# Middle stage rearranged between two streams: paired GpSimd work, fused sum and extreme, paired scores in the local attention

### What does this kernel compute?

```python
# L0, global attention: 8 heads of 128
attn_pos = relative_shift(einsum('bnqd,nkd->bnqk', Q + rel_pos_bias, rel_k))
a = softmax(einsum('bnqd,bnkd->bnqk', Q + rel_embed_bias, K) + attn_pos, axis=-1)
out = einsum('bnqk,bnkd->bnqd', a, V) @ w_out + b_out
# L1, state space: 256 channels, 16 states
dt = softplus(x_conv @ dt_w + dt_b)
h = exp(dt * A) * h + dt * B_t * x_t          # a scan over the tokens
y_t = sum(h * C_t, axis=-1)
y = (y + x_conv * Dp) * silu(gate) @ out_w + out_b
# L0, local attention: windows of 64 keys, 8 heads of 64
sim = einsum('bhwid,bhwjd->bhwij', bq, bk); sim[mask] = -max
attn = softmax(sim, axis=-1); out = einsum('bhwij,bhwjd->bhwid', attn, bv)
```

### What was edited?

- Middle stage, guest: states are scanned as before, but GpSimd weighs both channel halves of a state in one instruction of 128x1024 and adds them in one; the buffers lie side by side for it. The readout rows are stored and fetched by the SyncE queue, not the ScalarE queue.
- Middle stage, order: guest steps are dealt out by a count common to all engines (`so_far`), and VectorE runs the rest of the guest's prelude right after the host's norm; ScalarE makes all eight copies of the values.
- Middle stage, host: `tensor_tensor_reduce` makes the negated sum of scores and its minimum in one instruction for each of four tiles; ScalarE's exponential takes scale -1. GpSimd normalises the probabilities in one instruction a head (before: four of ScalarE). ScalarE copies the heads' output (before: VectorE).
- Local attention: `pair_scores` issues the scores of two groups together, even and odd heads in turn, which read rows 0 to 63 and rows 64 to 127 and write two banks. It is called in rounds 0, 2 and 4 of a pass; before, one group was issued in each of rounds 1 to 4 and two in round 0. Maxima and exponentials follow the new order.

```diff
     b.x_late = sb("x_late", [128, TOK])
-    b.y = sb("y", [128, TOK])
+    b.pair = sb("pair", [128, 2 * TOK])
+    b.y, b.cent = b.pair[:, 0:TOK], b.pair[:, TOK:2 * TOK]
     b.xn = sb("xn", [128, TOK])
-    b.cent = sb("cent", [128, TOK])
...
-        self.sums = (b.y[:], b.rows[:].rearrange("p t d -> p (t d)"))
-        self.c_sb = [b.cent[:], b.sq[:], *(carve(TOK) for _ in range(self.C_SLOTS - 2))]
+        self.sums = b.pair[:].rearrange("p (c n) -> p c n", c=2)
+        self.c_sb = [b.rows[:].rearrange("p t d -> p (t d)"), b.sq[:], *(carve(TOK) for _ in range(self.C_SLOTS - 2))]
...
         self.states = [early[:, n * TOK:(n + 1) * TOK] for n in range(2, 6)]
+        self.state_pairs = [early[:, n * TOK:(n + 2) * TOK].rearrange("p (c n) -> p c n", c=2) for n in (2, 4)]
...
         elif k == 5:
-            act.wait_ge(self.split_steps, 1)
-            act.dma_start(self.c_rows, self.bc[STATES:2 * STATES]).then_inc(self.c_stored, 16)
...
                 act.wait_ge(self.scanned, j - 1)
-            if j == 0:
-                for n in range(self.C_SLOTS - 1):
-                    self.load_c(act, n)
-            elif j % 2 == 0 and j // 2 + self.C_SLOTS - 2 < STATES:
-                self.load_c(act, j // 2 + self.C_SLOTS - 2)
...
         if n >= self.C_SLOTS:
-            queue.wait_ge(self.weighted, 2 * (n - self.C_SLOTS + 1))
+            queue.wait_ge(self.weighted, n - self.C_SLOTS + 1)
...
     def sync(self, sp, k):
-        pass
-
-    def weight(self, queue, engine, i):
-
-        n = i // 2
-        queue.wait_ge(self.scanned, i + 1)
+
+        j = k - self.PRELUDE
+        if k == 5:
+            sp.wait_ge(self.split_steps, 1)
+            sp.dma_start(self.c_rows, self.bc[STATES:2 * STATES]).then_inc(self.c_stored, 16)
+            sp.wait_ge(self.c_stored, 16)
+            for n in range(self.C_SLOTS):
+                self.load_c(sp, n)
+        elif j >= 2 and j % 2 == 0 and j // 2 + self.C_SLOTS - 1 < STATES:
+            self.load_c(sp, j // 2 + self.C_SLOTS - 1)
+
+    def weight(self, queue, engine, n):
+
+        queue.wait_ge(self.scanned, 2 * n + 2)
         queue.wait_ge(self.c_loaded[n % self.C_SLOTS], 16 * (n // self.C_SLOTS + 1))
-        engine.tensor_tensor(self.states[i % 4], self.states[i % 4], self.c_sb[n % self.C_SLOTS], ALU.mult).then_inc(self.weighted, 1)
+        states = self.state_pairs[n % 2]
+        engine.tensor_tensor(states, states, self.c_sb[n % self.C_SLOTS].unsqueeze(1).broadcast_to([128, 2, TOK]), ALU.mult).then_inc(self.weighted, 1)
...
         elif k == 5:
-            for c in range(2):
-                pool.memset(self.sums[c], 0.0).then_inc(self.added, 1)
-        elif 2 <= j <= self.SCANS + 1:
-            i = j - 2
+            pool.memset(self.sums, 0.0).then_inc(self.added, 1)
+        elif 3 <= j <= self.SCANS + 1 and j % 2 == 1:
+            n = (j - 3) // 2
             if not self.alone:
-                self.weight(pool, pool, i)
-            pool.wait_ge(self.weighted, i + 1)
-            pool.wait_ge(self.added, i + 1)
-            pool.tensor_tensor(self.sums[i % 2], self.sums[i % 2], self.states[i % 4], ALU.add).then_inc(self.added, 1)
+                self.weight(pool, pool, n)
+            pool.wait_ge(self.weighted, n + 1)
+            pool.wait_ge(self.added, n + 1)
+            pool.tensor_tensor(self.sums, self.sums, self.state_pairs[n % 2], ALU.add).then_inc(self.added, 1)
...
+                if i >= 4 and i % 2 == 0:
+                    dve.wait_ge(self.added, i // 2)
...
                 v.tensor_tensor(drive, self.u[:, j % 2], drive, ALU.mult).then_inc(self.driven, 1)
-            if self.alone and j >= 2:
-                self.weight(dve, v, j - 2)
+            if self.alone and j >= 3 and j % 2 == 1:
+                self.weight(dve, v, (j - 3) // 2)
         elif k == self.STEPS - 2:
-            dve.wait_ge(self.added, 2 + self.SCANS)
+            dve.wait_ge(self.added, 1 + STATES)
...
             for c in range(2):
-                gated.link(v.scalar_tensor_tensor(out=self.conv[:, c], in0=self.x_c[:, c], scalar=vec(b, ("Dp", c)), in1=self.sums[c],
+                gated.link(v.scalar_tensor_tensor(out=self.conv[:, c], in0=self.x_c[:, c], scalar=vec(b, ("Dp", c)), in1=self.sums[:, c],
...
     ROUNDS = AH + 2
+    PRELUDE = StateSpace.PRELUDE
+
+    def so_far(i, n):
+
+        return PRELUDE + max(0, 4 * (i - 1) + n + 1)
...
             norm.tensor(pe, b.x[:], (0, 1), steps=(1,))
-            beside.tensor(pe)
+            beside.tensor(pe, upto=3)
...
             for n in range(2 * TILES):
-                if n == 4:
-                    beside.tensor(pe)
                 if n >= 4:
-                    pe.wait_ge(v_copied_v if n % 2 else v_copied_a, (n - 4) // 2 + 1)
+                    pe.wait_ge(v_copied, n - 3)
...
                                  start=True, stop=True).then_inc(v_ready, 1)
-            beside.tensor(pe)
-            pe.wait_ge(v_copied_a, TILES)
-            pe.wait_ge(v_copied_v, TILES)
+            beside.tensor(pe, upto=4)
+            pe.wait_ge(v_copied, 2 * TILES)
...
                     pe.wait_ge(p_copied, TILES * (h + 2) + 3 - s)
-                pe.wait_ge(normed, GROUP_SEQS * h + s + 1)
+                pe.wait_ge(normed, h + 1)
...
             queries_keys(0)
-            beside.tensor(pe)
+            beside.tensor(pe, upto=5)
             distances(0, (0, 1, 2, 3))
-            beside.tensor(pe)
...
                     turn(i - 2, 1)
-                beside.tensor(pe)
+                beside.tensor(pe, upto=so_far(i, 0))
...
                     queries_keys(i + 1)
-                beside.tensor(pe)
+                beside.tensor(pe, upto=so_far(i, 1))
...
                     distances(i + 1, (0, 1))
-                beside.tensor(pe)
+                beside.tensor(pe, upto=so_far(i, 2))
...
                     distances(i + 1, (2, 3))
-                beside.tensor(pe)
+                beside.tensor(pe, upto=so_far(i, 3))
         @block.sync
...
                 sp.dma_start(pos, shifted(slot)).then_inc(p_loaded, 16)
+                if h == 0:
+                    beside.sync(sp, upto=PRELUDE)
+                elif h >= 2:
+                    beside.sync(sp, upto=so_far(h - 1, 3))
         @block.gpsimd
         def _(pool):
-            beside.gpsimd(pool, StateSpace.STEPS)
+            for i in range(ROUNDS):
+                beside.gpsimd(pool, upto=so_far(i, 1))
+                if 1 <= i <= AH:
+                    h = i - 1
+                    pool.wait_ge(inverted, h + 1)
+                    ins = pool.tensor_tensor(probs[h % 2], probs[h % 2], inv[:, h % 2].unsqueeze(2).broadcast_to([128, TILES, SEQ]), ALU.mult)
+                    ins.then_inc(normed, 1)
+                beside.gpsimd(pool, upto=so_far(i, 3))
         @block.scalar
...
             norm.scalar(act, (0, 1), steps=(1,))
-            beside.scalar(act)
-            for n in range(0, 2 * TILES, 2):
-                if n == 4:
-                    beside.scalar(act)
+            beside.scalar(act, upto=3)
+            for n in range(2 * TILES):
+                if n == 6:
+                    beside.scalar(act, upto=4)
                 act.wait_ge(v_ready, n + 1)
-                nc.scalar.copy(v_sb[:, n // 2, 0:half], bank(b, n % 4)).then_inc(v_copied_a, 1)
-            beside.scalar(act)
+                nc.scalar.copy(v_sb[:, n // 2, n % 2 * half:(n % 2 + 1) * half], bank(b, n % 4)).then_inc(v_copied, 1)
...
                 for s in range(GROUP_SEQS):
-                    act.wait_ge(maxed, GROUP_SEQS * h + s + 1)
+                    act.wait_ge(summed, GROUP_SEQS * h + s + 1)
                     for t in range(2 * s, 2 * s + 2):
-                        ins = nc.scalar.activation(probs[h % 2][:, t, :], probs[h % 2][:, t, :], ACT.Exp, bias=neg_max[:, h % 2, t:t + 1],
+                        ins = nc.scalar.activation(probs[h % 2][:, t, :], probs[h % 2][:, t, :], ACT.Exp, scale=-1.0, bias=neg_max[:, h % 2, t:t + 1],
...
-            def normalise(h):
-                act.wait_ge(inverted, h + 1)
-                for s in range(GROUP_SEQS):
-                    for t in range(2 * s, 2 * s + 2):
-                        ins = nc.scalar.activation(probs[h % 2][:, t, :], probs[h % 2][:, t, :], ACT.Identity, scale=inv[:, h % 2, t:t + 1])
-                    ins.then_inc(normed, 1)
             queries_keys(0)
-            beside.scalar(act)
             distances(0, (0, 1, 2, 3))
-            beside.scalar(act)
+            beside.scalar(act, upto=5)
...
                     queries_keys(i + 1)
-                beside.scalar(act, 2)
+                beside.scalar(act, upto=so_far(i, 1))
+                if i >= 2:
+                    act.wait_ge(o_ready, i - 1)
+                    if i >= 3:
+                        act.wait_ge(projected, i - 2)
+                    nc.scalar.copy(o_t, bank(b, 1)).then_inc(o_copied, 1)
...
                     distances(i + 1, (0, 1))
-                beside.scalar(act)
```

(84 more changed lines are left out.)

### What does the profiler show before the change?

How to read it: one execution, slowest core, us unless ns; L and a number is a source line. 1 busy time by engine, 2 the same in 40 slices (tenths; PEclk the granted TensorE clock), 3 DMA queues, 4 the chain that set the end, 5 groups by cost and what they waited for, 6 DMA issues and landing times. The chain is left out here.

```text
span 5147.9 us, 55859 instructions
## 1 busy us (share of the span) xinstructions
PE 4304.1 (84%) x17410; PEld 2567.8 (50%) x17410; DVE 3120.5 (61%) x5606; ACT 2750.6 (53%) x6089; POOL 2094.9 (41%) x1576
## 2 busy tenths in 40 slices
PE   6888897889878898798977989779897888878866
PEld 4446554555445564465644646346554555545522
DVE  4346557656576565765657656666557656576465
ACT  4456456455555455564555545645456455565432
POOL 3003335344264342543435434444345344264344
PEclk9799899999999999999999989999899999999877
DMA  3020013011131112211121111211113011131122
GB/s 97 1 82 1 30 39 115 28 44 43 31 109 39 33 45 64 74 45 35 50 78 54 50 33 50 90 40 50 34 40 114 25 48 37 31 115 33 49 78 77
DMA packets 188864, 274.41 MB, mean 53 GB/s; under 512 B 23448, under 2 KB 102900, under 8 KB 188532
## 3 DMA queue, kind: packets, MB, share of 16 engines
q1 hardware_dynamic: 167652, 234.89, 14.5%
q10 hardware_dynamic: 20880, 35.52, 2.3%
HBM read 215.54 MB, written 54.79 MB: 53 GB/s over the span
## 5 line engine op out<-in xcount | busy, mean ns | idle before, releaser
L592 POOL TENSOR_TENSOR work<-work 128x512 f32<-128x512 f32 x512 | 658.3, 1289 | 1129.7 <-DVE work L652 1065.7
L1347 POOL TENSOR_TENSOR work<-work,minus_half 128x8 f32<-128x8 f32 x256 | 468.1, 1842 | 623.4 <-DVE work L1330 621.9
L584 ACT ACTIVATE work<-psum 128x512 f32<-128x512 f32 x528 | 315.4, 598 | 565.5 <-PE psum L560 554.9
L652 DVE SCALAR_TENSOR_TENSOR work<-work,psum 128x512 f32<-128x512 f32 x528 | 361.9, 686 | 420.6 <-ACT work L584 420.4
L560 PE MATMUL psum<-work,w_up 128*128 128x512 f32 x1024 | 546.0, 616 | 69.5 <-DVE work L652 63.5
L566 PE MATMUL psum<-work,w_down 128*128 128x512 f32 x1024 | 537.9, 608 | 8.5 <-POOL work L592 8.5
L1447 ACT ACTIVATE work<-psum,work 128x128 f32<-128x128 f32 (+1 forms) x1024 | 393.4, 399 | 155.4 <-DVE work L1467 154.6
L1278 PE MATMUL psum<-wqkv,xn 128*128 128x512 f32 x768 | 395.8, 645 | 42.0 <-DVE xn L1571 36.9
L1411 PEld LDWEIGHTS psum<-work 128*128 128x128 f32 x3072 | 378.6, 192 | 71.3 <-issue 52.4
L1411 PE MATMUL psum<-work 128*128 128x64 f32 x3072 | 406.5, 276 | 0.0
L1372 PE MATMUL psum<-work 64*128 64x128 f32 (+1 forms) x2048 | 399.5, 328 | 0.0
(11 more groups left out here) (213 smaller groups left out, 8971.3 us busy)
## 6 DMA issues: line engine op xcount, KB each, us to landing
work<-expert_weight_rows SPq DMA_DIRECT2D x1024, 128.0 KB, 2.9
position_scores<-work SPq DMA_DIRECT2D x64, 768.0 KB, 3.5
work<-position_scores SPq DMA_DIRECT2D x64, 512.0 KB, 3.7
work<-state_readout_rows ACTq DMA_DIRECT2D x72, 256.0 KB, 3.3
cent<-state_readout_rows ACTq DMA_DIRECT2D x32, 256.0 KB, 3.5
sq<-state_readout_rows ACTq DMA_DIRECT2D x24, 256.0 KB, 3.5
rows<-in_L_attn_q SPq DMA_DIRECT2D x8, 256.0 KB, 3.3
expert_weight_rows<-work SPq DMA_DIRECT2D x16, 128.0 KB, 2.3
```

What stands on the lines that cost most here:

```text
L584: nc.scalar.activation(self.tanh_h[p % self.turns][0:rows], bank(b, self.ups[p % self.turns])[0:rows], ACT.Tanh, scale=0.5).then_inc(self. ...
L592: pool.tensor_tensor(h, h, self.weights[p % self.SLOTS], ALU.mult).then_inc(self.gated, 1)
L652: v.scalar_tensor_tensor(out=self.gate_h[p % 3][0:rows], in0=self.tanh_h[p % self.turns][0:rows], scalar=1.0, in1=bank(b, self.ups[p % sel ...
L1347: pool.tensor_tensor(half, half, b.minus_half[:].broadcast_to([128, LH]), ALU.pow).then_inc(self.inv_norm, 1)
```

### What were the times without the change?

| | before |
|---|---|
| median of 3 runs | 5152.49 us (5145.92 to 5158.0) |
| profiled execution: time, span | 5149.86 us, 5147.9 us |
| granted TensorE clock, mean | 0.927 |
| TensorE (PE) busy | 4304.1 us, 84% of the span |
| VectorE (DVE) busy | 3120.5 us, 61% |
| ScalarE (ACT) busy | 2750.6 us, 53% |
| GpSimd (POOL) busy | 2094.9 us, 41% |

### What was predicted before the run?

VectorE was taken to pace the joint middle loop, with GpSimd next, and TensorE to bound the local attention. From 5152 us, 77 us for the middle stages and 60 us for the paired scores gave 5015 us, range 4910 to 5115.

### Did it help?

Run time went down by 2.5%.

The changed kernel takes 5023.32 us (median of four runs, 5012.04 to 5029.75) against 5154.09 us: a ratio of 0.9746, 95% interval 0.9722 to 0.977. It is about 130 us faster. The forecast was 5015 us, range 4910 to 5115.

What follows compares the result with a forecast made beforehand.

Steps and rivals of the forecast that it cites:

- VectorE's work in the joint middle loop: Middle stage's loop: VectorE sets the pace and loses about 3.5 us of a 13.7 us round per head.
- The new limit: Middle stage's loop: GpSimd becomes the limit at 12.5 us a round; gain counted as 0.5 us a round, 4 a stage.
- the 0.7 us for waits: Middle stage's loop: VectorE now and then waits for GpSimd, as only two pairs of states are buffered; counted within the round.
- The earlier prelude: Ahead of the middle loop: guest's chain without value copies before it and an earlier readout store give back about 7 us.
- The joint middle stages together: Seven joint middle stages, loop and prelude together: 11 us each, 77 us in all.
- The local attention: TensorE-bound local stages: overlapping row halves save about 2 us in each of 64 passes, 128 us; 60 us left.
- the price of scores issued one round ahead instead of two: Local attention: maxima and exponentials show as waits on TensorE, set against the 128 us so that 60 us are left.
- stages which run alone move little: Stages of host or guest alone, outside the joint stages: little movement, with no size given.

### Why was the prediction right, and where its terms were off?

**The main cause, as forecast in kind: VectorE's work in the joint middle loop.** The prediction said that VectorE sets the pace of the loop and that the change takes from it one of two passes over the scores and a copy with its wait, about 3.5 us a head (the rows that it names add to 3.8). The trace shows 1.27 us (2.64 to 1.37) for the pass and 0.6 + 1.55 us for the copy: 3.4 us. With both put back alone the kernel took 5151.6 us against 5154.1 before the change, and a head 13.44 us as before; with only the two passes put back it took 5083.1 us and 12.15 us a head. So those two edits on VectorE carry the gain; what the paired scores add is offset by losses elsewhere. The paired instructions on GpSimd bring nothing alone, but they may be needed: in single instructions GpSimd's work in a round would be 8 x 1.274 + 1.89 = 12.1 us, an estimate from the rows, against the 11.36 us that a round takes. No run tried it.

**The new limit was named rightly and mis-sized.** The prediction had GpSimd take over at 10 units of 1.25 us = 12.5 us a head and counted 0.5 us of gain on a round of 13.7, which leaves 0.7 us for waits. GpSimd did become the limit, with no gap between its instructions, but a round is 11.36 us against 13.44: 2.1 us. Four sizes were off. The round before was 13.44 us, not 13.7. The add and weigh instructions of 128x1024 take 2.35 and 2.36 us, not twice the 1.274 us of a 128x512; four of them save 0.77 us. The normalising took 1.89 us, not 2.5. And the 0.7 us for waits was not needed: VectorE does wait for buffers (0.65 us ahead of a scan), but GpSimd, which sets the round, runs without a break. (The Trainium skill, "GPSIMD Engine Reference", section 3.1, names a fixed cost per instruction beside the cost per element; the 0.19 us between 2 x 1.274 and 2.36 agrees with such a part, paid once and not twice.) GpSimd is the limit by little: with the normalising back on ScalarE, 1.9 us less a round for GpSimd, the round was 10.96 to 11.31 us and the kernel took 5006.1 us, so moving the normalising is no part of the gain. From head 0 to head 7 a stage took 94.1 us before and 78.4 after: 15.7 us less where 4 were forecast (one scan of 28 has moved behind head 7).

**The earlier prelude gave nothing.** The prediction took 7 us a stage for the guest's chain coming first. Head 0 is indeed reached 7.2 us sooner, but the guest's first scan comes 54.2 us into the stage, not 50.1, and the end after head 7 is 7.5 us longer. The two belong together: before, three of the 32 scans lay ahead of head 0's sum of scores and one behind head 7's; now none lies ahead and five behind. At 1.9 us from one scan to the next, four more are 7.6 us, an estimate. So the front of the stage got shorter by work that its end has to do. That the scans start later has several causes. One is the store of the readout rows. It was moved to SyncE's queue to be early, but there it stands behind the position scores' store and waits for that one's landing (SyncE's queue after the change: start, us):

```profile
778.74 0.36 SPq L1061 DMA_DIRECT2D position_scores<-work  x1
782.28 0.37 SPq L1065 DMA_DIRECT2D work<-position_scores  x1
782.70 0.49 SPq L813 DMA_DIRECT2D state_readout_rows<-work  x1
```

The readout rows were ready at 772.8 us (772.02 + 0.74, the end of L867 in VectorE's timeline), 9.9 us before their store was issued; on ScalarE's queue, before, it was 9.2 us (785.79 to 794.98). ScalarE now waits 2.69 us for the store with the logarithm, which may not overwrite the rows before it has landed, and VectorE 3.54 us for the logarithm; before, these were 1.22 and 2.28 us (after, then before):

```profile
786.36 1.28 ACT L793 ACT_TABLE_LOAD   x1 [2.69 <-DMA state_readout_rows<-work]
788.82 1.22 DVE L887 TENSOR_TENSOR work<-work 128x1024 f32<-128x1024 f32 x1 [3.54 <-ACT work L793]
```

```profile
796.68 1.28 ACT L794 ACT_TABLE_LOAD   x1 [1.22 <-DMA state_readout_rows<-work]
799.14 1.23 DVE L885 TENSOR_TENSOR work<-work 128x1024 f32<-128x1024 f32 x1 [2.28 <-ACT work L794]
```

Besides, head 0's exponentials and head 2's queries and keys now stand ahead of the first decays on ScalarE: from the last step of the guest's prelude on VectorE to its first scan it takes 6.4 us (791.30 to 797.72), and before it took 2.7 (801.63 to 804.36). How much each costs was not tried alone.

**The joint middle stages together.** Forecast: 4 + 7 = 11 us a stage, 77 us. Measured: 15.4 us, 108 us. The loop was underestimated by 12 us and the prelude overestimated by 7. So the middle stages gave 31 us more than forecast, and the paired scores, 28 us where 60 were forecast, gave 32 less. That the whole came within 8 us of the forecast is luck: two errors of some 30 us cancel.

**The local attention: right mechanism, too large a size.** The prediction gave 128 us (2 us in each of 64 passes of the kernel) for score matmuls whose row halves overlap, less the price of scores issued one round ahead instead of two, and left 60 us. The halves do overlap: eight score passes of 64x192 take 0.92 us, the time of four before. (The Trainium skill, "TensorE: Matmul & The Clock Gate", "Part 3: Packing small matmuls", says that small matmuls in distinct row groups run concurrently; this trace agrees.) On TensorE the gain is even larger than forecast: it was busy 4300.3 us with the old order of scores and 4102.3 with the change, 3.1 us a pass. But with the halves held apart by a wait the kernel took 5097.6 us, with the old order 5051.6 us and with the change 5023.3 us: the overlap, with the wait that takes its place, makes 74 us, pairs without it (a shorter lead, and that wait) cost 46, and 28 us are left. TensorE was busy 11.8 us less in a third stage (198.84 to 187.07) and the stage only about 1 us shorter; against the kernel with the old order of scores and the new middle stage it is 3.1 us shorter (219.4 to 216.3). Most of what TensorE gave back turned into waits: ahead of its instructions in that stage they add to about 28 us, and to 18 before. The largest new ones are for the exponentials (L1444), which before the change no matmul's wait was for, and for the experts' gate (us in total, times, longest us; after, then before):

```profile
PE psum L560 <- DVE work L652: 7.3, 5, 2.5
PE psum L1398 <- ACT work L1444: 4.7, 5, 1.4
...
PE psum L1530 <- DVE work L1595: 2.3, 3, 0.9
```

```profile
PE psum L560 <- DVE work L652: 4.5, 3, 2.5
```

The step that failed is the equation of TensorE's busy time with the stage's time: 92% busy was taken as bound.

**What was left out.** The prediction said that stages which run alone move little. The host alone gained 11 us and the state space alone lost 12. There VectorE weighs the states and needs about 4.7 us for two scans. With the weighing and adding now in pairs, the buffers of a pair come free only when the whole pair is added (VectorE's timeline in the last group):

```profile
4870.11 1.27 DVE L902 TENSOR_TENSOR_SCAN work<-work,psum 128x256 f32<-128x256 f32 x2 [0.79 <-POOL pair L840]
...
4875.65 1.26 DVE L902 TENSOR_TENSOR_SCAN work<-work,psum 128x256 f32<-128x256 f32 x2 [0.79 <-POOL pair L840]
```

A pair takes 4875.65 - 4870.11 = 5.54 us where two scans took 4.71 before (5003.98 to 5008.69 us, starts of the scans in its timeline). It happens once in the kernel, so it costs 12 us and not a hundred.

### What carries over to other kernels?

When the engine that paces a loop gets less work, price the next engine from a row of the very shape that it will run: two halves joined into one instruction were 7% cheaper here (2.36 us against 2 x 1.274), and such sizes decided whether 0.5 or 2.1 us a head were won. An engine that is 92% busy is not yet the stage's limit; a shorter busy time counts only where no consumer's latency moves into the gap, so a change that packs work should be weighed together with the lead that it gives up. And a transfer moved to another queue is early only if nothing in that queue waits ahead of it. Last, where one part of a stage begins sooner, count the steps on either side of the mark: here head 0 came 7.2 us sooner because three scans no longer lay ahead of it, and the end of the stage did them instead.

### What did the runs show of the hardware that was not expected?

- Two row halves overlap on TensorE even when they are not alternated: with two heads of one half followed by two of the other, eight passes of 64x192 took 0.93 us; with four and four heads of 64x128, sixteen passes took 1.71 us, against 1.16 us alternated and 2.37 us with the halves kept apart.
- Around the end of the new middle stage TensorE has a slower clock. Before, the granted clock was 0.95 over the last 8 us of the middle stage and 1.00 over the 16 us after it; after the change it is 0.58 over the last 7 us and then 0.79 and 0.79 (windows of the changed kernel):

```profile
892.00:899.00 7.00, 5.28 (x6) 1.80 (x6) 3.70 (x6) 0.00 (x0) 0.00 (x0) 0.58 0.00 0
899.00:907.00 8.00, 5.48 (x10) 1.93 (x11) 0.02 (x1) 3.37 (x5) 0.00 (x0) 0.79 0.00 1
907.00:915.00 8.00, 5.50 (x16) 2.37 (x14) 2.67 (x8) 3.61 (x5) 0.49 (x2) 0.79 0.01 2
```

  It is not that the stage is shorter: with the two passes and the copy back on VectorE the middle stages take 172.5 us, and over the same stretches of the first of them the clock is 0.61, 0.79 and 0.79. TensorE was busy 7.91 of the last 14 us of the middle stage, and 8.61 of 14 before the change. Over the whole third stage the mean is 0.98 before and after. With the old order of scores but the new middle stage, the joint third stage took 219.4 us, against 217.3 us before the change with the same work in it; the clock was 0.57, 0.65 and 0.92 over these stretches in the first of them, and 0.96 over the whole stage. That the clock is the whole of these 2 us was not tested.
- The fused sum and extreme appears as two instructions, one of 0.42 us for 128x256 and a read of the accumulator of 0.08 us, that overlap: four tiles take 1.37 us, about half of the two passes over the same scores.
